# Log-sum-exp layers of a graph network: one-hots and flags placed between scans, and the edge network one pair further ahead

### What does this kernel compute?

```python
def scatter_logsumexp(src, index, n, tau=TAU, eps=EPS):
    scaled = src.astype(jnp.float32) / tau
    max_val = jax.ops.segment_max(scaled, index, num_segments=n)
    exp_val = jnp.exp(scaled - max_val[index])
    sum_exp = jax.ops.segment_sum(exp_val, index, num_segments=n)
    ...
h = x @ W_in.T + b_in
for i in range(L):
    src_feat = h[edge_src]
    agg = scatter_logsumexp(src_feat, edge_dst, N)
    hc = jnp.concatenate([h, agg], axis=-1)
    h_new = hc @ W_l[i].T + b_l[i]
    h_new = jax.nn.relu(layer_norm(h_new, gamma_l[i], beta_l[i]))
    h = ALPHA * h + (1.0 - ALPHA) * h_new
```

### Which lines change?

All of it acts in layers two and three alone (`l > 0`). VectorE's flags move from the middle of the maxima of group a to after the eighth maximum of group b, and the signal for the maxima of a comes before them. VectorE's one-hots move from ahead of the sums of group b into them: the first 8 after six sums, and each of the other 5 after four more. TensorE does four edge network pairs instead of three ahead of the one-hot products. ScalarE waits for the flags before its first copy of maxima, does the first pair between the two copies, and does three pairs instead of two ahead of the exponentials. No arithmetic is added or taken away.

```diff
-            def one_hots(self, v, i, b):
-                v.wait_ge(self.spread.sem, i * 2 + (b + 1) + self.spread.base)
-                for u in range(UPPERS4):
+            def one_hots(self, v, i, b, first, last):
+                if first == 0:
+                    v.wait_ge(self.spread.sem, i * 2 + (b + 1) + self.spread.base)
+                for u in range(first, last):
...
-                                early = n_pairs if l == 0 else 3
+                                early = n_pairs if l == 0 else 4
...
-                                def sums(fall, which):
-                                    for k, f in enumerate(range(which.start, which.stop)):
+                                def sums(fall, which, first=0, stop=D):
+                                    for k, f in list(enumerate(range(which.start, which.stop)))[first:stop]:
...
                                 maxima(in_c, neg_b)
-                                if l > 0:
-                                    maxima(slice(0, n_a // 2), neg_b)
+                                maxima(in_a, neg_b).then_inc(maxed.sem, 1)
+                                if l == 0:
+                                    maxima(in_b, neg_b).then_inc(maxed.sem, 1)
+                                else:
+                                    maxima(slice(n_a, n_a + 8), neg_b)
                                     by_pe.flags(v, i, b)
-                                    maxima(slice(n_a // 2, n_a), neg_b).then_inc(maxed.sem, 1)
-                                else:
-                                    maxima(in_a, neg_b).then_inc(maxed.sem, 1)
-                                maxima(in_b, neg_b).then_inc(maxed.sem, 1)
+                                    maxima(slice(n_a + 8, n_a + n_b), neg_b).then_inc(maxed.sem, 1)
...
                                     sums(fall_c, in_c)
-                                    by_pe.one_hots(v, i, b)
                                 v.wait_ge(risen.sem, risen.base + three + 2)
...
-                                    sums(top_b, in_b).then_inc(done[b].sem, 1)
+                                    sums(top_b, in_b, 0, 6)
+                                    by_pe.one_hots(v, i, b, 0, HOTS4)
+                                    for u in range(HOTS4, UPPERS4):
+                                        at = 6 + 4 * (u - HOTS4)
+                                        sums(top_b, in_b, at, at + 4)
+                                        by_pe.one_hots(v, i, b, u, u + 1)
+                                    sums(top_b, in_b, 6 + 4 * (UPPERS4 - HOTS4), n_b).then_inc(done[b].sem, 1)
...
+                                first_out = 2 if l == 0 else 3
                                 for k, (top, which) in enumerate(((top_a, in_a), (top_b, in_b))):
                                     s.wait_ge(maxed.sem, maxed.base + 4 * i + (2 * b + k + 1))
+                                    if l > 0 and k == 0:
+                                        s.wait_ge(by_pe.flagged.sem, i * 4 + (2 * b + 2) + by_pe.flagged.base)
                                     s.activation(top, rec[b][:, :, which], ACT.Copy).then_inc(copied.sem, 1)
-                                relu(i, b, 0)
-                                s.wait_ge(net_kept.sem, i * 32 + (net_kept.base + 16 * (b + 1)))
-                                for g in range(2):
+                                    if l > 0 and k == 0:
+                                        relu(i, b, 0)
+                                        s.wait_ge(net_kept.sem, i * 32 + (net_kept.base + 16 * (b + 1)))
+                                        out_of_net(i, b, 0)
+                                if l == 0:
+                                    relu(i, b, 0)
+                                    s.wait_ge(net_kept.sem, i * 32 + (net_kept.base + 16 * (b + 1)))
+                                    out_of_net(i, b, 0)
+                                for g in range(1, first_out):
                                     out_of_net(i, b, g)
...
-                                for g in range(2, n_pairs):
+                                for g in range(first_out, n_pairs):
                                     out_of_net(i, b, g)
```

### Where does the old version spend its time?

One profiled execution on the slowest core, in us unless ns is written; L12 is line 12 of the kernel. 1 busy time (PEld: TensorE's weight loads), 2 busy tenths in 40 slices (PEclk: granted clock), 3 DMA queues, 4 the chain that ended last, 5 costly groups with the idle time before them and its releaser, 6 DMA issues. The chain is left out here.

```text
span 18512.2 us, 234974 instructions
## 1 busy us (share of the span) xinstructions
PE 14045.9 (76%) x73766; PEld 8865.1 (48%) x74342; DVE 13118.3 (71%) x36985; ACT 2264.7 (12%) x3950; POOL 12862.1 (69%) x13673
## 2 busy tenths in 40 slices
PE   4555457774777749996898898894899689976997
PEld 2323323332333325555777777773555445543554
DVE  6777678886777756665788788885666566665666
ACT  2222222222232310001000000001000000000000
POOL 5777567774676647774777777774777577757776
PEclk7555567776777768887999999996888788877887
DMA  3333333332333322224999999993222222222222
GB/s 94 124 117 114 111 93 130 119 129 85 119 132 120 131 69 68 68 68 117 238 241 236 245 239 237 244 241 88 65 69 73 52 67 69 70 58 61 70 70 67
DMA packets 784180, 2225.90 MB, mean 120 GB/s; under 512 B 326562, under 2 KB 339788, under 8 KB 731388
## 3 DMA queue, kind: packets, MB, share of 16 engines
q1 hardware_dynamic: 213708, 1049.46, 17.0%
q0 software_dynamic: 429504, 498.34, 13.6%
q10 hardware_dynamic: 140336, 670.41, 13.5%
HBM read 1347.69 MB, written 869.48 MB: 120 GB/s over the span
## 5 line engine op out<-in xcount | busy, mean ns | idle before, releaser
L793 POOL DMA_INDIRECT got<-table,index x5784 | 5524.2, 955 | 1751.6 <-issue 1746.6
L655 PE MATMUL banks<-hot,parts 128*128 128x512 bf16 x18816 | 4452.2, 399 | 546.7 <-DVE kept_half L682 506.0
L793 POOL DMA_INDIRECT got<-table_a,index x3960 | 3745.5, 946 | 1192.1 <-issue 1191.3
L1655 PE MATMUL banks<-c_w,zt 64*128 64x256 f32 x28224 | 3346.6, 390 | 93.2 <-DVE logit L1713 48.8
L655 PEld LDWEIGHTS banks<-hot,parts 128*128 128x128 bf16 x19200 | 1969.6, 103 | 3018.0 <-DVE kept_half L682 569.0
L1655 PEld LDWEIGHTS banks<-c_w,zt 64*128 64x128 f32 x28224 | 2733.1, 192 | 512.8 <-DVE logit L1713 92.1
L880 PE MATMUL banks<-ea,w 64*128 64x256 f32 (+1 forms) x1600 | 776.2, 577 | 1529.5 <-ACT hid L1054 1505.1
L793 POOL DMA_INDIRECT xg<-table,index x1568 | 1480.6, 944 | 543.0 <-issue 477.6
L793 POOL DMA_INDIRECT qg<-table_q,index x1568 | 1491.3, 951 | 477.9 <-issue 471.8
L668 PE MATMUL banks<-fold,kept_half 128*128 128x64 f32 x8192 | 1415.4, 354 | 70.6 <-ACT got L690 70.6
L668 PEld LDWEIGHTS banks<-fold,kept_half 128*128 128x128 f32 x8192 | 1370.4, 265 | 107.3 <-ACT got L690 91.9
(11 more groups left out here) (380 smaller groups left out, 13512.4 us busy)
## 6 DMA issues: line engine op xcount, KB each, us to landing
hc<-in_edge ACTq DMA_DIRECT2D x1576, 288.0 KB
record<-rec SPq DMA_DIRECT2D x96, 3136.0 KB, 14.9
wg<-edge_net SPq DMA_DIRECT2D x392, 512.0 KB
record<-rec SPq DMA_DIRECT2D x96, 1617.0 KB, 5.8
edge_net<-net_out ACTq DMA_DIRECT2D x64, 2048.0 KB
record<-rec SPq DMA_DIRECT2D x29, 4032.0 KB, 16.3
got<-table,index POOLq DMA_INDIRECT x5784
edge_net<-net_out ACTq DMA_DIRECT2D x32, 2176.0 KB
```

The lines of the kernel that those rows point to most:

```text
L655: last = nc.tensor.matmul(bank[w][:, :], self.parts[:, k, j:j + 2, :].rearrange("p j f -> p (j f)"), self.hot[g][:, u, :], start=u == 0 an ...
L793: nc.gpsimd.indirect_dma_start(where[:, t, :], None, source, bass.IndirectOffsetOnAxis(ap=index[:, t:t + 1], axis=0)).then_inc(filled, 16)
L1655: last = nc.tensor.matmul(product[p % 2][:, c, :], zt[p % 2][c * D:(c + 1) * D, k, :], c_w[c * D:(c + 1) * D, k, :], start=k == 0, stop=k ...
```

### How long did it take before?

| | |
|---|---|
| median of 3 runs | 18508.76 us (18503.38 to 18523.42) |
| profiled execution, its own time | 18514.29 us |
| its span in the profile | 18512.2 us |
| TensorE matmul busy | 14045.9 us (76%) |
| VectorE busy | 13118.3 us (71%) |
| GpSimd busy | 12862.1 us (69%) |
| ScalarE busy | 2264.7 us (12%) |

### What did the forecast say?

VectorE was taken to bound the half-passes, with GpSimd's gathers close behind. Waits of 5.8 us removed less 4 us of new idling gave 1.8 us, times 64 is 115 us of 18,509: forecast 18,400 us, range 18,300 to 18,490.

### Did it help?

The edit hardly moved the run time (-0.49%).

| | before | after |
|---|---|---|
| median of 5 runs | 18508.61 us (18502.84 to 18523.42) | 18418.14 us (18406.28 to 18433.35) |
| ratio to before, 95% interval | | 0.9951 (0.9937 to 0.9966) |
| span of the profiled execution | 18512.2 us | 18416.3 us |
| mean half-pass, layer two | 60.28 us | 59.73 us |
| mean half-pass, layer three | 61.46 us | 59.82 us |

The kernel is faster by 90 us. A half-pass is measured from one of VectorE's first copies (line 979 before, 980 after) to the next one. In layer two of the changed kernel the starts at 2485.87 and 4277.88 us are 30 half-passes apart, which gives 59.73 us; the other means are taken in the same way. A half-pass of layer three became 1.64 us shorter, one of layer two only 0.55 us; over these 30 and 30 that is 66 us.

What follows compares the result with a forecast made beforehand.

Steps and rivals of the forecast that it cites:

- VectorE sets the pace: Half-passes of layers two and three: VectorE bounds them, GpSimd close behind; at most about 4 us of 60.5 can go.
- The waits for one-hot slots and codes: VectorE's waits for TensorE's slots (5.4 us) and spread codes (1.3 us) per half-pass: 0.9 us stays, 5.8 us go.
- ScalarE's first copy behind the flags, and the edge network's pair between the copies: Second copy of the maxima ends some 12 us after the flags, so VectorE stands idle about 4 us a half-pass.
- The way to a slower time: ScalarE's store wait before the second copy grows to 4 us every half-pass; VectorE loses 2 us net; about 18,640 us; slower: 0.12.
- the sum: Per half-pass of layers two and three: 5.8 less 4 is 1.8 us gained, times 64 is 115 us of 18,509.
- a microsecond: Possible shrinking of VectorE's wait for the exponentials, which the edge network's store may take back.

### Why was the prediction right, and where its account was not?

The forecast was 18,400 us, 109 us faster; measured were 18,418 us, 90 us faster. **The main cause is that the flags come later: with the late flags alone, put on the kernel before, it took 18428.6 us, 80 us less than before.** The one-hots spaced between the sums gained nothing alone (18512.6 against 18512.2 us) and some 70 us on top of the late flags (18361.6 us with both and the edge network as before, 151 us less than before). Moving the edge network one pair ahead gave 57 us of that back, which leaves some 90. With flags and edge network moved but the one-hots left in one block the kernel took 18602.4 us, 90 us more than before.

**VectorE sets the pace, with at most about 4 us to be had before GpSimd's gathers do.** Right. With both moves on VectorE and the edge network as before, a half-pass of layer two fell from 60.3 to 56.6 us, 3.6 us, and VectorE then waited for GpSimd's rows in every half-pass.

**The waits for one-hot slots and codes, 5.8 us of a half-pass, go.** The size was nearly right: those two fell by 5.4 us, 1.4 us stayed where 0.9 was estimated. The step that failed is that this was booked as a gain without asking what VectorE meets next. With the spacing alone, the wait ahead of the flags grew from 2.3 to 7.1 us in layer two and from 3.7 to 9.0 in layer three, which is all that was won. TensorE makes the products of one half-pass in some 28 us from the first one-hot on (3013.89 to 3042.26 us in the trace before; with one pair fewer among them 26.6 us in the trace after, 3010.65 to 3037.21), and the flags stood early in the next half-pass and waited for them. The prediction had no term for the flags' move at all. That move puts 42 of a half-pass's 64 maxima ahead of the flags, where 19 were, so TensorE has 23 scans more of VectorE's time, about 5 us, to finish in.

**ScalarE's first copy behind the flags, and the edge network's pair between the copies, cost VectorE 4 us.** The mechanism was right. Measured were 4.6 us in layer two and 6.1 in layer three for both copies. The second copy's share, 3.5 and 5.5 us, is gone altogether with the edge network as before, so it is the pair between the copies, with its wait for the store. The first copy's share, 1.1 and 0.5 us, is another matter: ScalarE loads its tables ahead of it in every other half-pass, and behind late rows TensorE's fold, which stands ahead of it too, ran at half its clock.

**The way to a slower time: the edge network's store holds ScalarE between its two copies.** It came true in part, in layer three. ScalarE waited 5.5 us a half-pass for the store there (1.9 before) and 1.4 in layer two. With the store cut in two and its first half sent early, the half-pass of layer three fell from 59.8 to 58.2 us and the kernel took 18360.0 us. So this wait cost 58 us of the possible gain, nearly all of it in layer three; a loss would have needed it in every half-pass of both layers.

**What the sum did not have.** The waits for products and exponentials fell by 2.9 us in layer two and 2.4 in layer three, of which "a microsecond" had been thought possible. Against that, VectorE now ends a half-pass of layer two before GpSimd's last gathers, and with the edge network finished sooner SyncE starts a 512 KB load and a 3136 KB store beside them. In ten of 30 half-passes the last rows then come 5.8 to 9.0 us after the last gather's end, where 1.6 to 1.8 us are the rule, and VectorE waits 2.5 us for rows on the mean half-pass. Holding the store back until the rows were there took 0.9 us off that layer's half-pass (18389.2 us); 53 of the 74 us of waiting stayed. In layer three the edge network has nine pairs and ends later, and so do the load and the store (5280.35 and 5281.04 us, where the half-pass had ended at 5275.6), so the gathers were not touched there. That is why layer two gained only 0.55 us a half-pass, against 1.64 in layer three: its half-passes without late rows took 56.2 to 57.9 us, where 60.3 had been the mean.

So the total came out near by luck, since terms of both signs were left out: some 2.6 us of gain at the flags and exponentials, and 1.3 us of loss for late rows and 1.3 us for the costlier copies, as means of both layers.

### What carries over to other kernels?

A wait that is filled with other work is won only if the engine's next wait does not hang on the same slow producer; follow the producer (here TensorE's row of products from the first one-hot to the last) to its own consumer, and move that one back as well. Ahead of a change on one engine, ask which transfers its earlier end will start, and what they then run beside: in layer two the same two moves on VectorE were worth 3.6 us of a half-pass where the transfers began 1.3 us or more after the last gather, and 0.55 us where they often began before its end and a pair stood between the copies. Work that is put between two steps another engine waits for is paid for as far as that engine has nothing else to do, even on an engine that is idle most of the time: of the pair's 4.9 us (3052.80 to 3057.71 us) VectorE lost 3.5, with ScalarE busy 30% of those layers.

### What did the runs show of the hardware?

In layer two, after its first half-pass, the last gather's rows landed 1.6 to 1.8 us after its end where the 512 KB load began 0.4 us before that end or later. They landed 4.3 to 5.7 us after it where the load alone had begun 0.8 to 1.7 us before it (record stored after the gathers), and 5.8 to 8.0 us after it where a store of 3136 KB had begun too, at most a microsecond before it (the changed kernel). The Trainium skill says in the page "DMA: Bandwidth & Descriptors", section "Issuing engines are not separate DMA queues", that transfers started by the scalar, sync or GpSimd engine run on the same 16 DMA engines and interleave. The trace agrees: the load and the store were SyncE's, and the gather that came 7.5 us after its end beside them was GpSimd's.

A late gather also cost TensorE its clock. In a half-pass of layer two of the changed kernel whose rows VectorE waited 7.71 us for (from 3027 us on) TensorE had stood idle for 8.36 us when the flags came, the granted clock was 0.50 (1.2 GHz), and the fold's 16 matmuls took 3.68 us; in the next half-pass, with 0.85 us of idle time, the clock was 1.00 (2.4 GHz) and the same fold took 2.00 us. The fold took 3.67 us in each of the ten half-passes with late rows and 2.00 in the other twenty. ScalarE's first copy stands behind the fold, so in nine of these ten VectorE waited 2.73 us for it, where 1.05 to 1.08 us were the rule with a table load and nothing without one: 1.7 us come on top of the late rows themselves. The stretches of the changed kernel (busy us by engine with instructions, then the granted clock, the DMA share and GB/s):

```profile
3045.00:3050.00 5.00, 4.43 (x18) 3.99 (x18) 5.00 (x23) 0.38 (x1) 3.78 (x5) 0.50 0.14 32
3105.00:3107.00 2.00, 1.68 (x15) 1.69 (x16) 2.00 (x10) 0.00 (x0) 1.58 (x2) 1.00 1.00 426
```

ScalarE loads its tables again (1.28 us) at the first copy of every other half-pass, though its functions do not change from pass to pass. Before the change that lay off the path; now that VectorE waits for the copy, it lies on it in those half-passes (5291.95 us in layer three, for one): there VectorE waits 1.0 us for the first copy, and in the half-passes of layer three between them not at all.
